# Routing of the last two batches around their inverse transform, a second buffer for the rows of the last batch, and the loads of the sums after the loads of the row tiles

## The edit

- `body(7)` on PE transposes the normed batch 6 into banks 0 and 1 (before: 6 and 7, after DVE's second product) and computes its gates ahead of the inverse products. DVE takes the logits between its two products and the top 4 behind them; ranks come right after the inverse products, slots before the residual.
- The shared expert's second product for batch 6 and its sum move into `body(8)`, between the steps that route batch 7. That of batch 7 moves behind the transposes of the first two pairs of row tiles. The first table is made after the norm of batch 7, no longer between the products and the projection.
- The last batch's rows get a buffer of their own, `row_last`, in place of unused space, `ob0` and `more_parts`, which lie over it now. ACT fills it, and POOL scatters it, in `body(8)`, right behind the 16 scatters of batch 6; before, they were spread over turns 1 to 4. ACT fills the four tiles of batch 6 between its other work, and POOL starts on each tile when it is full.
- SP issues the four loads of a batch's sums at the end of the turn, after the loads of the row tiles, with a wait for results in every second turn. The load of padding rows at the end of `expert_rows` moves from batch 0 to batch 2.

The diff, cut; new functions whose content is moved without change (`gates`, `shared_in`, `logits`, `top`, `gated`) are left out:

```diff
         w13_lo = sb("w13_lo", [P, W13], F32R)
-        sb("spare0", [P, (UC * 2080 + 4 * DC * 3 * D * 2 + 4 * DC * L * 2 - 4 * W13) // 4])
...
-        ob0 = sb("ob0", [P, TT, D])
-        ob = [ob0[:, :, :], xtok[:, :, :]]
-        more_parts = sb("more_parts", [P, PARTS * D])[:, :]
+        row_last = sb("row_last", [P, TT, TOPK, ROW])
+        later = row_last[:, :, :, :].rearrange("p t k r -> p (t k r)")
+        ob = [later[:, 0:TT * D].rearrange("p (t d) -> p t d", d=D), xtok[:, :, :]]
+        more_parts = later[:, TT * D:(TT + PARTS) * D]
 
 
...
+        def x1_bank(i, c):
+
+            return c if is_end(i) else 6 + c
+
+        def row_of(i):
+
+            return row_last if isinstance(i, int) and i == B - 1 else row
+
...
-                if is0(i):
+                if isinstance(i, int) and i == 2:
 
...
-            batches(sp, body, 1, B - 3)
+            batches(sp, body, 3, B - 3)
...
             def last(b, q, h, u):
 
-                if u == 0:
-                    if is0(b):
-                        sp.wait_ge(stored[0], 16 * (B // 2))
-                        sp.wait_ge(stored[1], 16 * (B // 2))
-                    if in_tail(b) and b == LAST_B:
-                        for n in range(UNROLL):
-                            sp.wait_ge(res_out[n], 16 * NTURN)
-                if u % 2 == 0 and has_this(b):
-                    t = u // 2
+                if u == UNROLL - 1 and has_this(b):
+                    load_parts(b, q)
+
+            def load_parts(b, q):
+
+                if is0(b):
+                    sp.wait_ge(stored[0], 16 * (B // 2))
+                    sp.wait_ge(stored[1], 16 * (B // 2))
+                if in_tail(b) and b == LAST_B:
+                    for n in range(UNROLL):
+                        sp.wait_ge(res_out[n], 16 * NTURN)
+                elif not in_tail(b) and q == 0:
+                    for n in range(UNROLL):
+                        sp.wait_ge(res_out[n], 16 * (b + NTURN0))
+                for t in range(TT):
                     if not is0(b):
                         sp.wait_ge(ln_bn, TT * (B + b - 1) + t + 1)
                     sp.dma_start(yb[t],
...
                     pool.wait_ge(dve_slot, SLOT_N * i)
-                    if has_this(i):
+                    pool.wait_ge(dve_row, 3 * i)
+                    late = isinstance(i, int) and i >= B - 1
+                    if not late:
                         pool.wait_ge(act_row, TT * i)
-                        pool.wait_ge(dve_row, 3 * i)
-                        pool.sem_inc(pool_seen, 1)
-                        for n in range(TT * TOPK):
-                            scatter(n, 1 - q)
-                    else:
-                        pool.sem_inc(pool_seen, 1)
-
-            def scatter(n, q):
+                    pool.sem_inc(pool_seen, 1)
+                    for n in range(TT * TOPK):
+                        if late and n % TOPK == 0:
+                            pool.wait_ge(act_row, TT * (i - 1) + n // TOPK + 1)
+                        scatter(n, 1 - q, row_of(i - 1))
+
+            def scatter(n, q, src):
 
                 pool.indirect_dma_start(
                     out=rows_d, out_offset=bass.IndirectOffsetOnAxis(ap=slot[q][:, n:n + 1], axis=0),
-                    in_=row[:, n // TOPK, n % TOPK, :], in_offset=None).then_inc(scattered, 16)
-
-            batches(pool, body, 1, B - 3)
+                    in_=src[:, n // TOPK, n % TOPK, :], in_offset=None).then_inc(scattered, 16)
+
+            batches(pool, body, 3, B - 3)
...
-                if isinstance(g, int) and 1 <= g < 1 + TOPK:
-                    n = (g - 1) * PAIRS + j
-                    if n == 0:
-                        pool.wait_ge(dve_row, 3 * B)
-                    if n % TOPK == 0:
-                        pool.wait_ge(act_row, TT * (B - 1) + n // TOPK + 1)
-                    scatter(n, (B - 1) % 2)
...
+                    transpose_x1(i, q)
+                    if is_end(i):
+                        gates(i)
...
+                if is_end(i):
+                    ranks(i, 6)
+                    project_out(i)
+                    shared_in(i)
+                elif not has_this(i):
+                    gates(i, 4)
+                    shared_out(i - 1)
+                    shared_in(i)
+                    ranks(i, 5)
+                elif not is0(i):
+                    gates(i)
+                    shared_in(i)
                 if has_next(i):
                     transpose_z(i + 1)
                 if has_this(i) and not is_end(i):
                     project_out(i)
-                if not is0(i):
-
-                    pe_e.wait_ge(dve_aT, i)
-                    pe_e.wait_ge(dve_lg, 2 * i)
+                if not is0(i) and has_next(i):
+                    shared_out(i)
+                    ranks(i, 6)
+
+            def transpose_x1(i, q):
+
+                pe_e.wait_ge(act_x1, TT * i)
+                if is_end(i):
+                    pe_e.wait_ge(dve_acc, 2 * (i - 1))
+                elif has_this(i):
+                    pe_e.wait_ge(dve_V, 2 * NF * (i + 1))
+                else:
+                    pe_e.wait_ge(dve_slot, SLOT_N * (i - 1))
+                for c in range(DC):
                     for t in range(TT):
-                        mm = te_.matmul(bank[t // 2][:, (t % 2) * D:(t % 2 + 1) * D], aT[:, t * P:(t + 1) * P],
-                                        sw2[:, :], start=True, stop=True)
-                        if t % 2:
-                            mm.then_inc(pe_sh, 1)
-                    pe_e.wait_ge(dve_top, TOP_N * i)
-                    if has_next(i):
-                        pe_e.wait_ge(act_zT, 2 * (i + 2))
-
-                    for s in range(TT + 1):
-                        at = TT - s
-                        mm = te_.matmul(bank[6][:, 0:(TT + 1) * E], (ones if s else tri)[:, :],
-                                        maskp[:, at:at + TT + 1, :].rearrange("p t e -> p (t e)"),
-                                        start=(s == 0), stop=(s == TT))
-                    mm.then_inc(pe_rank, 1)
+                        mm = te_.transpose(bank[x1_bank(i, c)][:, t * P:(t + 1) * P],
+                                           x1[1 - q][:, t, c * P:(c + 1) * P], ident[:, :])
+                    mm.then_inc(pe_x1T, 1)
+
...
-            pe_e.wait_ge(lo_made, (W13 + W2) // LOW)
             pe_e.wait_ge(tab_ready, 32)
 
-            pe_e.wait_ge(dve_acc, 2 * B)
+            pe_e.wait_ge(dve_acc, 2 * (B - 1))
...
+                    if isinstance(k, int) and k == 0:
+                        pe_e.wait_ge(dve_slot, SLOT_N * B)
...
+                    if isinstance(k, int) and k == 0:
+                        shared_out(B, 6)
+                        pe_e.wait_ge(lo_made, (W13 + W2) // LOW)
...
-                        pe_e.wait_ge(dve_slot, SLOT_N * B)
+                        pe_e.wait_ge(dve_acc, 2 * B)
...
-                if not (is0(i) or is1(i)):
+                if has_this(i) and not (is0(i) or is1(i)):
                     store_acc(i - 2, q)
-                if not has_this(i):
-                    fill_rows(i - 2, q)
                 if has_next(i):
                     short_conv(i + 1, 1 - q)
+                if not has_this(i):
+                    fill_rows(i - 2, q, range(1, 2))
                 if not is0(i):
                     for c in range(DC):
                         act.wait_ge(pe_x1T, 2 * (i - 1) + c + 1)
-                        sc.copy(x1T[:, c, :], bank[6 + c][:, :]).then_inc(act_x1T, 1)
+                        sc.copy(x1T[:, c, :], bank[x1_bank(i, c)][:, :]).then_inc(act_x1T, 1)
+                if not has_this(i):
+                    silu(i - 2)
+                    fill_rows(i - 2, q, range(2, 3))
                 if has_next(i):
                     x0_taps(i + 1)
                 if not is0(i):
                     act.wait_ge(dve_lg, 2 * i)
                     sc.activation(ex[:, :, :], lg[:, :, :], ACT.Exp).then_inc(act_exp, 1)
-                    act.wait_ge(pe_h, i)
-                    after(act, pe_sh, 2 * (i - 1))
-                    sc.activation(aT[:, :], bank[2][:, :], ACT.Silu).then_inc(act_silu, 1)
+                if not has_this(i):
+                    fill_rows(i - 2, q, range(3, TT))
+                    fill_rows(i - 1, 1 - q)
+                if not is0(i) and not is_end(i):
+                    silu(i - 1)
+                if not has_this(i):
+                    store_acc(i - 2, q)
                 if has_next(i):
                     copy_zT(i + 1)
                 if not is0(i) and has_next(i):
@@ -1066,19 +1111,25 @@
 
                     act.wait_ge(ln_var, i + 1)
                     sc.activation(sd[:, :], var[:, :], ACT.Sqrt).then_inc(ln_sd, 1)
+                if is_end(i):
+                    fill_rows(i - 1, 1 - q, range(1))
+
+            def silu(i):
+
+                act.wait_ge(pe_h, i + 1)
+                after(act, pe_sh, 2 * i)
```

(202 more changed lines are left out.)

38 lines of the change are left out of this document (removed).

## The program it belongs to

```python
def block(x):                                   # (8, 512, 256)
    u = short_conv(x @ W_in + b_in)             # three taps; 768 channels
    x0, x1, v = split(u, 3)
    v = causal_fft_conv(v * x1, k, bias)        # done in the kernel as products with transform matrices
    x = layernorm(x + (v * x0) @ W_out + b_out)
    probs = softmax(x @ gate.T)                 # 16 experts
    top_w, top_idx = top_k(probs, 4)
    top_w = top_w / sum(top_w)
    moe = sum_k top_w[k] * ((silu(x @ w1[e_k].T) * (x @ w3[e_k].T)) @ w2[e_k].T)   # e_k = top_idx[k]
    shared = (silu(x @ sw1.T) * (x @ sw3.T)) @ sw2.T
    return layernorm(x + moe + shared)
```

## Baseline

| What | Value |
|---|---|
| time, median of 3 runs | 637.7 us |
| profiled execution, its own time | 634.89 us |
| its span | 633.2 us |
| PE busy | 552.9 us (87%) |
| DVE busy | 478.0 us (75%) |
| POOL busy | 370.5 us (59%) |
| ACT busy | 354.3 us (56%) |
| mean granted TensorE clock | 0.94 |
| scatters of rows, line 636 | 128, mean 1060 ns |
| scatters of results, line 651 | 144, mean 979 ns |

### One profiled run, no edit

How to read it: one execution, slowest core, us unless ns; L and a number is a source line. 1 busy time by engine, 2 the same in 40 slices (tenths; PEclk the granted TensorE clock), 3 DMA queues, 4 the chain that set the end, 5 groups by cost and what they waited for, 6 DMA issues and landing times.

```text
span 633.2 us, 11688 instructions
## 1 busy us (share of the span) xinstructions
PE 552.9 (87%) x3264; PEld 484.0 (76%) x3265; DVE 478.0 (75%) x1101; ACT 354.3 (56%) x697; POOL 370.5 (59%) x340
## 2 busy tenths in 40 slices
PE   5799598999999999999677699898999999999353
PEld 3487586888888888888554599787999999899242
DVE  5839799998999899998987485434666689899243
ACT  3716183676857666667135175445767667677212
POOL 0352315477786868775725637777776666666700
PEclk9789798999999999999795889998999999999767
DMA  7579120233434334325864248837666889997274
GB/s 259 159 177 412 39 68 4 92 135 98 142 104 141 96 106 130 117 94 196 282 220 135 92 135 269 260 126 222 220 193 187 317 290 346 400 358 304 100 273 158
DMA packets 72898, 118.06 MB, mean 186 GB/s; under 512 B 10023, under 2 KB 54632, under 8 KB 72555
## 3 DMA queue, kind: packets, MB, share of 16 engines
q1 hardware_dynamic: 43114, 62.89, 30.8%
q0 software_dynamic: 21136, 45.76, 21.2%
q10 hardware_dynamic: 8608, 8.93, 4.1%
HBM read 73.38 MB, written 48.40 MB: 192 GB/s over the span
## 4 chain that ended last, share of the span: by engine, by line
PE 64%; DVE 15%; DMA 6%; issue 6%; POOL 4%; ACT 3%; SPq 0%; POOLq 0%; ACTq 0%; DVEq 0%
PE bank L859 7%; PE bank L709 7%; PE bank L861 7%; PE bank L860 7%; PE bank L799 7%; PE bank L688 6%; PE bank L732 5%; PE bank L909 4%; PE bank L820 3%; POOL expert_rows L636 3%; PE bank L936 3%; PE bank L883 2%; DMA token_parts<-ty,goes 2%; DMA row<-token_parts 2%; PE bank L722 2%
## 5 line engine op out<-in xcount | busy, mean ns | idle before, releaser
L651 POOL DMA_INDIRECT token_parts<-ty,goes x144 | 141.0, 979 | 68.7 <-issue 65.1
L636 POOL DMA_INDIRECT expert_rows<-row,slot x128 | 135.6, 1060 | 71.6 <-issue 36.0
L859 PE MATMUL bank<-w_hi,xtT_hi 128*128 x288 | 88.8, 308 | 1.3 <-DVE xtT_lo L1504 1.3
L861 PE MATMUL bank<-w_hi,xtT_lo 128*128 x288 | 82.4, 286 | 0.0
L860 PE MATMUL bank<-w_lo,xtT_hi 128*128 x288 | 82.0, 285 | 0.0
L1487 DVE TENSOR_TENSOR taT_lo<-bank,taT_hi 128x256 fp32r<-128x256 f32 x72 | 30.3, 421 | 42.3 <-ACT taT_hi L1087 39.2
L1496 DVE SCALAR_TENSOR_TENSOR ta<-bank,xt,tsl 128x128 f32<-128x128 f32 x144 | 43.6, 345 | 20.6 <-ACT tsl L1093 20.6
L688 PE MATMUL bank<-zt,mats 128*128 128x256 f32 x256 | 57.9, 382 | 0.3 <-DVE slot L1380 0.2
L799 PE MATMUL bank<-mats,Y 128*128 128x256 f32 x256 | 58.0, 386 | 0.0
L859 PEld LDWEIGHTS bank<-w_hi,xtT_hi 128*128 128x128 f32 x288 | 55.8, 194 | 2.5 <-issue 2.1
L860 PEld LDWEIGHTS bank<-w_lo,xtT_hi 128*128 128x128 f32 x288 | 55.8, 194 | 0.0
(11 more groups left out here) (179 smaller groups left out, 1397.5 us busy)
## 6 DMA issues: line engine op xcount, KB each, us to landing
xt<-expert_rows SPq DMA_DIRECT2D x144, 129.0 KB, 3.4
row<-token_parts SPq DMA_DIRECT2D x24, 640.0 KB
more_parts<-token_parts SPq DMA_DIRECT2D x8, 640.0 KB
xT<-in_xT SPq DMA_DIRECT2D x8, 512.0 KB, 3.9
xtok<-in_x SPq DMA_DIRECT2D x8, 512.0 KB, 3.5
w_hi<-in_w POOLq DMA_DIRECT2D x1, 4096.0 KB, 16.1
token_parts<-acc ACTq DMA_DIRECT2D x8, 512.0 KB, 3.0
w_lo<-in_w SPq DMA_DIRECT2D x4, 1024.0 KB, 10.3
```

The costliest lines, as they stand in the source:

```text
L636: pool.indirect_dma_start(out=rows_d, out_offset=bass.IndirectOffsetOnAxis(ap=slot[q][:, n:n + 1], axis=0), in_=row[:, n // TOPK, n % TOPK ...
L651: pool.indirect_dma_start(out=parts_d, out_offset=bass.IndirectOffsetOnAxis(ap=goes[:, q_ * UNROLL + u:q_ * UNROLL + u + 1].bitcast(U32), ...
L859: te_.matmul(ps, x_hi, w_hi, start=first, stop=False)
L861: return te_.matmul(ps, x_lo, w_hi, start=False, stop=last)
```

## On the chip

The edit saved 2.0% of the run time.

The changed kernel takes 624.3 us (median of ten runs, 618.13 to 626.71) against 637.0 us for the kernel before; the ratio is 0.9797, with a 95% interval of 0.9768 to 0.9827. The forecast was 626.2 us. The execution that the profile shows took 621.92 us, with a span of 620.1; eight of the ten timed runs lie above 624, so this profile shows one of the better runs.

A forecast was written before the change was run, and what follows sets the result against it. PE sets the pace in the batches and row tiles; the change acts on the passage between. Terms of 6.5 + 3.3 + 2 + 1, written as near 12.5 us, were taken as 11.5, giving 626.2 us, range 621.5 to 632.0.

The forecast's parts named there:

- the 6.5 us for it: 399 to 436 us: POOL's 30 scatters fill the 37 us, so PE loses 6.5 us to full result buffers.
- the second buffer would bring 3.3 us on top: First row tiles, 364.79: ACT filling the single row buffer cost PE 3.32 us; the second buffer removes this wait.
- the first expert product would come 2 us earlier: Before the inverse products: the 6.63 us gap at 307.09 is filled, so the product at 355.94 comes some 2 us earlier.
- The danger that the forecast named: Low halves, made after the routing on DVE, delay the first expert product to about 368 us; time near 640; slower: 0.05.
- the block's times: POOL's row scatters in one block should run from about 326 to 369 us, before the first result is due.
- the sums' loads cost nothing: SP's loads of the sums have pairs of slack either way: nothing gained or lost.
- the passage: The stretch between the batches and the row tiles, where the change acts; gains of 6.5, 3.3, 2 and 1 us.
- the largest term: The 6.5 us PE loses to full result buffers from 399 to 436 us, while POOL is full of scatters.
- 1 us to it: Granted clock of 0.95 in both windows behind, worth 1.7 us each; about 1 us comes back with the gaps.

## Looking back

### Why the forecast of 626 us came out, and which of its terms did not

**The main cause.** The kernel went from 637.0 to 624.3 us because POOL's queue no longer holds back the row tiles. The last batch's 16 row scatters, at 1.27 us each with their issue, used to stand between the result scatters of turns 1 to 4; POOL then had 15.2 us of work in a turn that PE does in 11.2, the result buffers stayed full, and PE ran 224 matmuls from 399 to 436 us instead of 316. With these scatters alone put back the changed kernel took 635.6 us, ratio 0.9976 (0.9943 to 1.0009): nearly all of the gain was gone.

That the result buffers were full shows in ACT's waits from 375 to 436 us. Before it writes `goes`, where the next results are to be sent, it waits until the scatter that used the buffer has landed. Here it is in the kernel before, then in the kernel after:

```profile
ACT goes L1106 <- DMA token_parts<-ty,goes: 24.6, 13, 3.3
```

```profile
ACT goes L1157 <- DMA token_parts<-ty,goes: 8.1, 7, 2.0
```

And the chain that ended last in the kernel before (start, length, what; SPq is SP's queue) runs through POOL's scatters, then through the last row scatter and the load of turn 6's first tile, which may start only when all rows are scattered:

```profile
423.98 2.23 DMA token_parts<-ty,goes
426.51 0.96 POOL token_parts L651
427.47 0.30 issue
427.78 1.26 DMA token_parts<-ty,goes
429.04 2.54 DMA expert_rows<-row,slot
431.60 0.69 SPq L127
432.47 0.33 SPq L531
432.99 2.04 DMA xt<-expert_rows
```

So POOL held PE back in two ways, by full result buffers and by the late last rows; the forecast named only the first. How the loss divides between them no run shows.

**That POOL is full was right; the 6.5 us for it were too few.** The forecast took PE's idle time from 399 to 436 us, 37 minus 30.52 us. But busy time includes matmuls that were drawn out, some at the lower clock. The instructions count better: 92 more matmuls in the same window, at 316 in 37 us (8.5 per us), are 10.8 us, an estimate. With the sums' loads as before the change, taking the scatters out of the turns brought the ratio from 0.9898 to 0.9725: 11.0 us, good to about 3 by the two intervals; with the new loads the same step was 0.9976 to 0.9797, 11.4 us. (The trace lacks a few matmuls, so counts of single windows are good to a few.)

**That the second buffer would bring 3.3 us on top was wrong.** The forecast held that ACT, filling the single row buffer late, cost PE the wait of 3.32 us at 364.79, and that the second buffer would remove it. With single buffer and scatters in the turns the changed kernel took 634.2 us, with the second buffer 635.6; the intervals overlap, and the wait is gone in both. Batch 6's rows now leave early enough that the single buffer is free in time. The buffer is needed for another reason: it is what lets ACT fill the last rows while the others are still being sent, and so makes the block possible. The windows from 345 to 399 us hold 355 matmuls now and 340 before, 15 at 8.5 per us, so by this estimate 1.8 us in all where the forecast had 5.3 from two terms, this one and the next.

**That the first expert product would come 2 us earlier was wrong.** In the traces it went from 355.94 to 356.72; counted from the forward products of batch 7 (293.35 before, 294.47 after) it is 0.3 us earlier, and in the five other runs with the new routing 0.5 to 1.3. The forecast held that DVE, busy for 22.63 of 25 us up to 345, sets this, and that its moved work would pack better. But the ranks of batch 7 now stand behind two products of the shared expert, and PE does these at a low clock (0.51 from 329 to 335 us, 0.57 from 335 to 340). This timeline of the changed kernel shows PE's steps and then DVE's idle time before the slots:

```profile
334.04 3.76 PE L863 MATMUL bank<-sw,aT 128*128 128x256 f32 x8
337.60 4.46 PE L854 MATMUL bank<-x1T,sw 128*128 128x512 f32 x8
341.89 0.34 PE L876 MATMUL bank<-maskp,tri 128*128 128x80 f32 x2
...
343.17 0.23 DVE L1459 TENSOR_TENSOR slot_e<-bank,base 128x64 f32<-128x64 f32 x1 [3.55 <-PE bank L876]
```

DVE stands for 3.55 us, and all low pieces of the weights that are still to be made, eight of the twelve, stand behind it. DVE was busy for only 18.38 of 25 us from 320 to 345. This is read from the trace; no run changed this order alone. The danger that the forecast named, that the low pieces hold the first product back to 368 us, did not come.

**What the routing's new place is worth was missed.** The forecast counted on it for the block's times (326 to 369 us; it ran from 326.7 to 372), but priced it only by the 2 us of an earlier first product. With the old routing, the block and the second buffer alone brought 0.9898, about 6.5 us; the new routing brought that to 0.9725, 11.0 us more. It starts batch 6's scatters at 326.7 instead of 337.1, and so ends the block at 371 instead of 380, just before the first result. With the old routing PE stands once for 7.80 us, because POOL is still sending rows. Beside the old form of the other, each part is worth 6.5 us, and both are worth 17.5. That they help each other, 17.5 against 13, is only just clear of the noise: the two ratios of 0.9898 rest on four executions each and reach from 0.9847 to 0.9949 and from 0.9866 to 0.993.

**That the sums' loads cost nothing was wrong, by 4.6 us.** The forecast said that they have slack either way. With the loads as before the change the kernel took 619.9 us, ratio 0.9725 (0.9698 to 0.9752), against 0.9797 (0.9768 to 0.9827) for the change. A second pair agrees: with the last batch's scatters in the turns, the kernel took 635.6 us (0.9976) with the new loads and 630.2 (0.9898) with the old, 5.0 us by the ratios. The new form puts a batch's four loads of 640 KB in a row at the end of a turn, and adds a wait for results. With the old order and that wait, at the start of the turn, the time was 631.8 us (0.9926): the wait held SP's queue for 12.6 us in the late turns, and taking it away brought 12.8 us. In its place at the end of the turn the profiled run shows only 3.3 us of it (four times, 1.6 at most), and 2.3 us of PE waiting for parts in four places, against 1.3 us in one before. That profile went 2.4 us faster than the median and does not show where all of the 4.6 us go. The pair with the scatters in the turns, both profiled within 1 us of their medians, puts the loss behind turn 6: from its first row tile to the last instruction 203.0 us with the new loads and 199.3 with the old. How much is the order and how much the wait stays open: the new order without the wait was not run.

**The sum.** The forecast added 6.5, 3.3, 2 and 1 us for the passage, which is 12.8 and not the 12.5 that it wrote, put nothing for the loads, and took 11.5 off 637.7. The passage brought 17.5 us and the loads took 4.6 back, so the change brought 12.9 in all. The mechanism of the largest term, POOL's queue, was right; that the total fell so near was luck, since two errors nearly cancelled. With the old loads the same passage took 619.9 us, below the forecast's range of 621.5 to 632.0.

**The clock.** The forecast gave 1 us to it. Before, the granted clock was 0.95 in both windows from 366 to 436 us, and after it is 1.00, which is 3.5 us more of full clock in 70. It falls with the stalls: in the kernel before it was at 0.69 to 0.74 from 365 to 371 us, behind the wait of 3.32 us, and at 0.76 from 429 to 436 us, when PE waited for the last rows. These two drops are gone. The one at the first expert product stays: in the kernel before the clock was at 0.50 from 356 to 359 us, after PE had been busy for only 1.53 us from 350 to 354; in the changed kernel PE had no work from 345 to 350 us, and the clock was 0.50 from 350 to 357, and 1.00 again from 360. The Trainium skill, "TensorE: Matmul & The Clock Gate", "What's actually happening", says that the default state is throttled and activity releases it, with 1.2 and 2.4 GHz as the two levels; the traces here agree, with 0.50 and 1.00 of full clock in short windows. From 345 to 366 us the changed kernel had less clock than the one before, 0.67 against 0.90, and over the whole profiled run the mean is 0.94 in both. In that stretch DVE is busy for 17.06 of 21 us and holds up PE's steps, so most of the lower clock should cost little. What the clock is worth in all no run shows. With the scatters still in the turns and the old loads (630.2 us) it is 1.00 in both windows already, so this gain came with the routing's new place and is no part of the 11.0 us.

### What to carry to other kernels

When one queue serves two streams, compare its load per turn with the turn of the pacing engine, and move the stream that can go early into a block ahead of the loop; then make the block start early enough to end before the loop needs the queue. Size a stall by the instructions that a window lacks, not by its idle time. Do not put a wait into a load queue ahead of loads that other engines need unless what it waits for is surely done: a wait that costs its own engine nothing delays everything queued behind it.

### What the runs showed of the hardware

The loads' queue is in order, and its waits are paid by others: 12.6 us of waits for results on SP's queue, each 1.6 us at most, went with 6.5 us of waits on PE and two stretches at a lower clock (0.83 from 520 to 530 us, 0.66 from 550 to 560), and 12.8 us of time that were gone without the wait. The Trainium skill, "DMA: Bandwidth & Descriptors", "Anatomy of one DMA — SWDGE (gpsimd) path", says that DMA engines do not wait on semaphores and that any such wait happens on the issuing sequencer before dispatch; this trace agrees, with the 12.6 us put down to SP's queue and not to a DMA.

In the late turns the DMA engines are full as well: from 530 to 550 us of the kernel before their share is 1.04 at 399 to 402 GB/s, and from 550 to 560 us of the run with the added wait at the start of the turn it is 1.04 at 402 GB/s. Loads take longer to land there: those of the row tiles, 129 KB each, took 3.4 us in the median over the whole of the kernel before, 5.8 us from 480 to 600 us of it, and 7.7 us in the same stretch of the run with the added wait. The 640 KB load for which PE waited 3.78 us in that run, issued at 545.55, took 7.69 us, not far above the median of 6.8 us for its kind: it was issued late more than it was slow.
